# The order of a step in two attention stages: the third score tile, the selector copies, the value additions and the own part

**Trace summary.** How to read it: one execution, slowest core, us unless ns; L and a number is a source line. 1 busy time by engine, 2 the same in 40 slices (tenths; PEclk the granted TensorE clock), 3 DMA queues, 4 the chain that set the end, 5 groups by cost and what they waited for, 6 DMA issues and landing times.

```text
span 590.2 us, 8577 instructions; the slowest of 8 cores (582.6 to 590.2 us)
## 1 busy us (share of the span) xinstructions
PE 508.2 (86%) x2999; PEld 216.3 (37%) x2999; DVE 400.6 (68%) x1132; ACT 294.0 (50%) x678; POOL 72.4 (12%) x78
## 2 busy tenths in 40 slices
PE   8999999996979987898998779786778899787993
PEld 4533323232534541353222323333555422354321
DVE  7787899875569573469995457545555887657466
ACT  2798789885141414233778280611652442443640
POOL 6133000000160410060000001120001000100001
PEclk9879999998899997896999999978879799996998
DMA  8634767400000000044000000000000000000000
GB/s 217 177 99 113 205 77 95 109 1 2 0 1 1 1 1 1 0 108 107 1 2 1 1 1 0 2 0 2 1 0 2 1 1 1 1 0 2 0 1 18
DMA packets 21685, 19.96 MB, mean 34 GB/s; under 512 B 8811, under 2 KB 20843, under 8 KB 21259
## 3 DMA queue, kind: packets, MB, share of 16 engines
q1 hardware_dynamic: 21643, 19.42, 14.4%
HBM read 12.90 MB, written 6.51 MB: 33 GB/s over the span
## 4 chain that ended last, share of the span: by engine, by line
PE 45%; DVE 18%; ACT 8%; issue 3%; POOL 2%; DVEq 0%; POOLq 0%; ACTq 0%
PE pair L509 9%; DVE neg_t L2181 4%; PE pair L642 4%; PE pair L523 3%; PE heads_bank L1168 2%; PE heads_bank L1290 2%; PE pair L1078 2%; ACT prob_t L1514 2%; PE heads_bank L1172 2%; ACT arena L1718 2%; PE heads_bank L1195 2%; PE pair L1033 1%; PE heads_bank L829 1%; PE pair L681 1%; ACT arena L1325 1%
## 5 line engine op out<-in xcount | busy, mean ns | idle before, releaser
L2181 DVE TENSOR_REDUCE neg_t<-pair 128x1 f32<-128x512 f32 x167 | 106.5, 685 | 11.9 <-PE pair L793 8.8
L1438 ACT ACTIVATE prob_t<-pair 128x512 f32<-128x512 f32 x160 | 87.7, 610 | 12.9 <-PE pair L817 11.3
L1794 POOL TENSOR_TENSOR stat<-stat,minus_half 128x4 f32<-128x4 f32 (+1 forms) x24 | 27.1, 1130 | 450.1 <-DVE stat L2097 377.0
L642 PE MATMUL pair<-zeros_t 128*128 128x512 bf16 x264 | 66.1, 399 | 3.2 <-DVE neg_t L2181 2.5
L509 PE MATMUL pair<-xt,w_parts 64*128 64x512 f32 (+2 forms) x204 | 57.9, 686 | 7.9 <-ACT arena L1658 3.9
L2353 DVE TENSOR_TENSOR arena<-arena,pair 128x1024 f32<-128x1024 f32 (+1 forms) x38 | 44.5, 1190 | 25.8 <-PE pair L1078 24.7
L829 PE MATMUL heads_bank<-prob_t,arena 128*9 128x512 f32 x384 | 50.2, 595 | 4.0 <-ACT prob_t L1438 4.0
L817 PE MATMUL pair<-q_t,arena 64*128 64x512 bf16 x160 | 50.6, 383 | 2.9 <-ACT q_t L1325 0.6
L793 PE MATMUL pair<-arena 64*128 64x512 bf16 x140 | 43.5, 388 | 2.7 <-ACT prob_t L1438 2.0
L1325 ACT ACTIVATE xt<-pair 128x256 f32<-128x256 f32 x18 | 6.9, 385 | 71.4 <-PE pair L681 71.4
L642 PEld LDWEIGHTS pair<-zeros_t 128*128 128x128 bf16 x264 | 25.0, 101 | 34.9 <-issue 9.6
(11 more groups left out here) (414 smaller groups left out, 925.6 us busy)
## 6 DMA issues: line engine op xcount, KB each, us to landing
arena<-spread_rows SPq DMA_DIRECT2D x20, 192.0 KB, 3.6
skew<-kern SPq DMA_DIRECT2D x1, 2264.0 KB, 25.2
w_parts<-in_split SPq DMA_DIRECT2D x2, 1024.0 KB, 8.2
whole<-in_whole SPq DMA_DIRECT2D x1, 1866.5 KB, 10.4
spread_rows<-ahead SPq DMA_DIRECT2D x14, 128.0 KB, 2.6
scan_t<-skew SPq DMA_DIRECT2D x1, 1224.0 KB, 7.0
spread_rows<-ahead SPq DMA_DIRECT2D x6, 192.0 KB, 3.1
w_parts<-in_split SPq DMA_DIRECT2D x1, 960.0 KB, 10.4
```

Source lines behind the costliest of these rows:

```text
L642: pe.matmul(bank[:, 0:512], zeros_t[:, 0:P], zeros_t[:, :], start=True, stop=True)
L1438: act.activation(pb, pair.view_one(st, i, "e", jt, h), ACT.Exp).then_inc(*pair.free(st, i, "e", jt, h))
L1794: finish(pool, pool.tensor_tensor(L.stat[:, 3, a:b], L.stat[:, 2, a:b], minus_half[:, a:b], ALU.pow), rstd_ready, st, L.n, tag)
L2181: dve.tensor_reduce(neg_t[:, b, it, h:h + 1], ps, AX.X, ALU.max, negate=True).then_inc(*pair.free(st, i, "m", it, h))
```

**Old kernel.**

| what | number |
|---|---|
| time, median of 3 runs (lowest, highest) | 589.08 us (588.56, 592.24) |
| the profiled execution: its time, span of its slowest core | 592.36 us, 590.2 us |
| busy, share of the span: TensorE, VectorE, ScalarE, GpSimd | 86%, 68%, 50%, 12% |
| first attention, between units: from the turn at 33.97 us to the one at 126.08 us | 7 units |
| fourth stage, turns of the maxima | 273.77, 285.40, 298.93, 312.57 us |
| VectorE's waits for the value products, first stage | 2.2 us, 2 waits |
| ten selector copies on ScalarE, 79.4 to 108.8 us | 6.1 us |
| ScalarE's wait ahead of the second stage's first softmax exponential (169.12 us) | 8.98 us |

**Task.**

```python
h = _L0_tok_ref(x, ...)                           # first stage: 8 heads of 8 columns, two sources
h = h + _L0_attn_ref(_layernorm(h, axis=-1), ...) # second stage: sparse block
h = h + _L0_ffn_ref(_layernorm(h, axis=-1), ...)  # third
h = h + _L1_attn_ref(_layernorm(h, axis=-1), ...) # fourth stage

def _L0_tok_ref(...):
    def cross_attn(xcat):
        ...
        dots = jnp.einsum('bhid,bhjd->bhij', q, k) * scale
        attn = jax.nn.softmax(dots, axis=-1)
        out = jnp.einsum('bhij,bhjd->bhid', attn, v)
    ...

def _L1_attn_ref(x, w_qkv, w_proj, b_proj, temperature):
    ...
    attn = jnp.einsum('bhnd,bhmd->bhnm', q, k) * scale
    diag_mask = jnp.eye(N, dtype=attn.dtype) * jnp.asarray(-1000000000.0, attn.dtype)
    attn = attn - diag_mask                       # a token's own score is raised
    attn = jax.nn.softmax(attn / temperature[0], axis=-1)
    out = jnp.einsum('bhnm,bhmd->bhnd', attn, v)
```

**Change tried.** Four things are altered. In `ORDER` the turn (t) moves two places back, behind the third score tile and the third exponent tile. The ten selector copies leave ScalarE's steps of the first stage; they are made in four larger copies in the second stage, behind lane 1's squares, and TensorE waits for them ahead of the third stage instead of VectorE ahead of the second. VectorE's value additions of lane 1 come behind the third entry of a step's order instead of at its head. The own part of the fourth stage is made by GpSimd, in the same two operations, and VectorE waits for it where it adds it.

```diff
-            "tok": ("e0 m1 m2 e3 t m3 e2 m0 e1 w", "e0 m1 m2 e3 w m3 e2 o m0 e1", "e0 m1 m2 e3 s m3 e2 m0 e1 w", "e0 m1 m2 e3 w m3 e2 m0 e1"),
-            "l1": ("e0 m1 m2 e3 t m3 e2 m0 e1 w", "e0 m1 m2 e3 w m3 e2 o m0 e1", "c e0 m1 m2 e3 s m3 e2 m0 e1 w", "e0 m1 m2 e3 w m3 e2 m0 e1"),
+            "tok": ("e0 m1 m2 e3 m3 e2 t m0 e1 w", "e0 m1 m2 e3 w m3 e2 o m0 e1", "e0 m1 m2 e3 s m3 e2 m0 e1 w", "e0 m1 m2 e3 w m3 e2 m0 e1"),
+            "l1": ("e0 m1 m2 e3 m3 e2 t m0 e1 w", "e0 m1 m2 e3 w m3 e2 o m0 e1", "e0 m1 m2 e3 s m3 e2 m0 e1 w", "e0 m1 m2 e3 w m3 e2 m0 e1"),
...
-                for name, *strip_no in ORDER[st][step % 4]:
+                for at, (name, *strip_no) in enumerate(ORDER[st][step % 4]):
+                    if at == 3 and "l" in do and 0 <= step - LATER_STEP[st] < len(LATER[st]):
+                        do["l"](lanes[1], LATER[st][step - LATER_STEP[st]])
...
+                    pe.wait_ge(*set_a.at("sel"))
...
-                elif k - DOUBLINGS < len(SPREADS):
...
+            def spread_selectors():
+                copy(sel0[:, :, :].rearrange("p a (j d) -> p (a j) d", j=2), sel8s[:, 0:4].unsqueeze(2).broadcast_to([P, 4, 64]))
+                copy(sel1[:, :, :], sel8s[:, :].unsqueeze(2).broadcast_to([P, 8, P]))
+                copy(sel2[:, :, :], sel8s[:, :].unsqueeze(2).broadcast_to([P, 8, HID]))
+                copy(sel3[:, :, :], sel16s[:, :].unsqueeze(2).broadcast_to([P, 16, P])).then_inc(*set_a.inc("sel"))
...
                     i.then_inc(*act_rsp.inc(st, n, "square"))
+                    spread_selectors()
...
+            def own_part(st, i):
+                n, _, g = ATT[st][i]
+                L, S, mine = lanes[n], lanes[n].small, slice(4 * g, 4 * g + 4)
+                pool.wait_ge(*v_ready.at(st, n, 0))
+                pool.wait_ge(*act_rsp.at(st, i))
+                finish(pool, pool.tensor_tensor(S[:, 6, :, mine], S[:, 4, :, mine], S[:, 5, :, mine], ALU.subtract), p_step)
+                o = L.own[:, g, :, :].rearrange("p t (h d) -> p t h d", h=4)
+                pool.tensor_tensor(o, L.v[:, 0, :, 4 * g:4 * g + 4, :], S[:, 6, :, mine].unsqueeze(3).broadcast_to([P, NT, 4, 9]), ALU.mult)\
+                    .then_inc(*own_weighed.inc(st, i))
...
                     split(st, lanes[1], 0)
+                    for i in range(len(ATT[st])):
+                        own_part(st, i)
...
-                dve.wait_ge(*set_a.at("sel"))
...
-                def own_part(i):
-                    if st != "l1":
-                        return
...
-                    dve.wait_ge(*act_rsp.at(st, i))
...
+                        dve.wait_ge(*own_weighed.at(st, i))
                         finish(dve, dve.tensor_tensor(o, ps[:, :, :, 0:9], o, ALU.add), pair, st, i, "s")
...
-                run_schedule(st, dict(h=lambda L, what: later(st, L, what), m=maxima,
-                                      c=own_part, s=normalise, n=next_stage))
+                run_schedule(st, dict(l=lambda L, what: later(st, L, what), m=maxima,
+                                      s=normalise, n=next_stage))
```

More of the change, by code:

```diff
@@ L453, in audio_tower @@
         set_a = signal("set_a")
+        own_weighed = signal("own_weighed")
         set_p = signal("set_p")
@@ L542, in audio_tower @@
         POWER_STEP = 9
-        SPREADS = [(0, 0, 4), (1, 0, 4), (1, 4, 8), (2, 0, 3), (2, 3, 6), (2, 6, 8), (3, 0, 4), (3, 4, 8), (3, 8, 12), (3, 12, 16)]
         STACKS = {
@@ L2200, in maxima @@
                         finish(dve, dve.tensor_tensor(parts[2], left, parts[1], ALU.subtract), maxima_ready, st, i)
-                def own_part(i):
-                    if st != "l1":
-                        return
-                    n, _, g = units[i]
-                    L, S, mine = lanes[n], lanes[n].small, slice(4 * g, 4 * g + 4)
-                    dve.wait_ge(*act_rsp.at(st, i))
-                    step(dve.tensor_tensor(S[:, 6, :, mine], S[:, 4, :, mine], S[:, 5, :, mine], ALU.subtract))
-                    o = L.own[:, g, :, :].rearrange("p t (h d) -> p t h d", h=4)
-                    step(dve.tensor_tensor(o, L.v[:, 0, :, 4 * g:4 * g + 4, :], S[:, 6, :, mine].unsqueeze(3).broadcast_to([P, NT, 4, 9]), ALU.mult))
                 def normalise(i):
```

**Outcome.** The kernel now needs 0.53% more time.

The changed kernel takes 593.11 us (median of 20 executions, 590.32 to 622.21), the kernel before beside it 589.24 us (20 executions): ratio 1.0053, 95% interval 1.004 to 1.0066. It is half a per cent slower. The ratios, mean spans and counts of cores of this document, and the times said to be of the counted executions, leave out executions in which one die ran slower than the other.

The account below looks back on a forecast made before the run. VectorE was taken to set the pace in the first attention stage, TensorE and ScalarE close behind, and was busy 38.43 of 41 us in the fourth. Gains 3 + 1.5 + 2 + 1 = 7.5 us, a little lost: 582.5 us, range 576.5 to 588.5.

Parts of the forecast that it names:

- the third score tile ahead of the turn: First stage: a stored score tile saves about 0.45 of VectorE's 0.67 us waits in each of seven units, 3 us.
- The value additions: First stage: placed behind two maxima, they give back 1.5 us of the 2.2 us waited at a step's head.
- The selectors: 6.1 us of ScalarE; leaving the first stage earns about nothing, in a second-stage wait of 8.98 us they cost nothing.
- The own part: Fourth stage: out of VectorE's row of maxima, it saves 0.5 us with issue gaps in each of four units, 2 us.
- the new order: Fourth stage: perhaps 0.3 us more saved in each unit, 1 us.
- The way to the other side: Twelve units: later turn delays ScalarE's shifted-query copies, next exponent scores wait, 0.9 us a unit, near 593 us; slower 0.08.

Follow-up runs that it names:

- the delay added: Changed kernel with turn and value additions at their old places, plus nine idle VectorE reductions in the unit with lane 1's work; 595.34 us, ratio 1.0105.

**Why the prediction was wrong.**

The prediction was 582.5 us, faster by 1.1%, and named four gains. The kernel became half a per cent slower.

**The step that failed: the third score tile ahead of the turn.** The turn is the place in a unit where TensorE turns the row maxima and adds them to the queries; the change put it two places later, behind one more score tile and one more tile of exponent scores. The prediction read two waits of VectorE for scores, 0.48 and 0.19 us a unit, as what the turn holds up, and expected to win back 0.45 us in each of seven units, 3 us. In a steady unit the waits became 0.62 and 0.19 us, and the unit kept its 12.64 us. And in the units in which ScalarE has other work, the later turn lost time: with the turn alone put back to its old place in the changed kernel, the first stage's seven units took 92.3 us instead of 95.2 (92.1 in the kernel before). So the later turn, with 2.9 us, is the main cause of the measured outcome. The score tile that went ahead was worth little: behind the turn it had run beside an exponent tile, and between the turn and the next step's tiles 2.27 us became 1.97 (102.55 to 104.82 us before, 106.67 to 108.64 now, on core 2 of both traces).

The prediction also took VectorE for the engine that sets the pace in every unit of the stage. Its own rows of a steady stretch had TensorE and ScalarE slightly busier (27.52 and 27.46 us of 30, VectorE 27.15), and in the unit with lane 1's projections TensorE was busy for 15.42 of 16.24 us and VectorE for 12.34, so a wait of TensorE there lengthens the unit.

What the later turn cost was not looked at: all tiles share seven accumulator banks in turn, so moving the turn back two places gave it other banks, no longer those that the step ahead had used but one that ScalarE reads in the same step. TensorE then waited 1.4 us (1.37 to 1.59 by core) for ScalarE ahead of the turn, where ScalarE was busy copying the queries of lane 1, the core's second clip; with the turn placed one place later instead of two, the wait for the exponential went away and one of 0.9 to 1.1 us for the query copy took its place. No run gave the turn banks of its own at the later place; that the wait changes its reader with the place is the evidence for the banks. The Trainium skill, in "PSUM — Partial Sum Buffer", section "PSUM bank collisions raise a hardware error", says to guard the accumulator with semaphores by bank and quadrant (by bank as the simple version) and not by address. This kernel guards by bank: the turn waited for a reader whose data it has nothing to do with, 1.37 us on six of eight cores. No run here takes the guard away.

**The value additions.** VectorE's two additions of lane 1's values were moved from the head of a step to behind two reductions. The prediction counted 1.5 us back, from waits of 2.2 us ahead of them. They cost time instead: put back alone, they shortened the seven units by 1.4 us, and where the turn was already back, by 0.8. The 2.2 us were not lost to the additions. VectorE had no scores then either, and the additions filled idle time. In the changed kernel the first of them had its product at 53.41 us, VectorE stood idle until 54.04 us, and the addition began at 55.24, behind two reductions. There the additions take 0.4 us each between reductions and free their accumulator bank late, which TensorE waited for (0.5 us).

**The selectors**, copies that ScalarE now makes in the second stage instead of the first, were said to be worth about nothing in the first stage and to cost nothing in the second. With only turn and value additions put back, the first stage's units came out 0.6 us below the kernel before, so they were worth about that; in the second stage the exponentials began 4.70 us after them. The second part was right; the first had the size wrong, as 0.42 us came back in one unit that had only two of the ten copies.

**The own part**, two small operations of each unit of the fourth stage, went from VectorE to GpSimd. 2 us were expected, 0.5 us a unit. The last two units became 0.54 and 0.55 us shorter, and those of the kernel in which only the own part was moved became as short. The size in the unit was right; where the own part alone was moved, only part of it reached the end (ratio 0.998). The further 0.3 us a unit from the new order did not come. The Trainium skill, in "GPSIMD Engine Reference", section "1. Specifications", says that GpSimd's interface to the data memory is shared with VectorE, with contention where VectorE's instruction runs in a two-port mode or has two inputs there. The reductions, most of VectorE's work in the fourth stage, have one input, in the accumulators; their mean there is 685 ns before and 684 ns in the changed kernel, so no contention shows on them, which agrees.

**The way to the other side** in the prediction was also the turn and ScalarE, but by another path: that the next exponent scores would wait for ScalarE's copies of the shifted queries, 0.9 us in all twelve units. The wait is ahead of the turn, not behind it, and stands in three units, where ScalarE is loaded. That its time, near 593 us, lies beside the measured one is chance.

**The sum.** First stage +3.1 us (turn 2.9, value additions 0.8, selectors -0.6), fourth stage -1.6 (its three units, 39.1 to 37.5 us). Over all cores of the counted executions the mean span was 587.4 us; the kernel before, in 43 executions beside the experiments, had 584.7, so the mean core lost 2.6 us, and 1.1 us of it is in neither stage's units. The slowest core decides the time: its mean went from 587.2 to 590.9 us, 3.7 us. So about 1.0 us came from a wider spread of the cores, which the prediction did not consider at all.

**What to carry to other kernels.**

Where tiles go through a ring of accumulator banks, moving one tile in the order changes which reader each later tile waits for; count back the length of the ring from the moved tile, and see what that reader does at that time in every unit, not only in a steady one. A wait ahead of a small operation is a cost only if the engine had other work ready; if not, the operation was free where it stood, and moving it behind ready work makes it cost its full time. And a gain in one stage is to be looked for in the slowest core's end, not in the stage.

**What the runs showed of the hardware.**

The cores of one execution, with the same program, end up to 5 us apart, and the late ones have the lower granted clock. In the changed kernel's profile, cores 2 and 3 have their last turn of the fourth stage at 313.69 and 313.89 us, and end at 591.2 and 586.0 us. Their stretches behind it (the stretch, us; busy time and count of PE, PEld, DVE, ACT, POOL; granted clock as a share of 2.4 GHz, where 0.5 is the lower level, 1.2 GHz; DMA share; GB/s), core 2 and then core 3:

```profile
360.00:390.00 30.00, 24.42 (x109) 9.20 (x106) 14.70 (x38) 12.03 (x27) 3.94 (x4) 0.89 0.00 1
390.00:432.00 42.00, 30.86 (x252) 18.90 (x253) 23.89 (x60) 14.07 (x46) 3.37 (x2) 0.88 0.00 1
432.00:480.00 48.00, 40.97 (x302) 23.10 (x303) 32.98 (x116) 22.51 (x57) 2.05 (x2) 0.86 0.00 1
```

```profile
360.00:390.00 30.00, 23.91 (x118) 9.53 (x114) 15.71 (x40) 12.32 (x28) 3.94 (x4) 0.94 0.00 1
390.00:432.00 42.00, 28.60 (x255) 17.24 (x256) 23.75 (x60) 15.65 (x49) 3.38 (x2) 0.94 0.00 1
432.00:480.00 48.00, 41.56 (x317) 22.25 (x316) 35.61 (x118) 22.15 (x54) 2.05 (x2) 0.95 0.01 1
```

The same fillers (matmuls of zeros) and the transposes behind them, TensorE's timeline (start, us, engine, line, operation, tiles, count, idle before), core 2 and then core 3:

```profile
391.80 5.52 PE L644 MATMUL pair<-zeros_t 128*128 128x512 bf16 x17 [0.91 <-DVE rows L2285]
397.15 0.60 PE L684 MATMUL pair<-whole,ahead 128*128 128x128 f32 x4
```

```profile
390.08 4.06 PE L644 MATMUL pair<-zeros_t 128*128 128x512 bf16 x18 [0.69 <-DVE rows L2285]
394.58 0.65 PE L684 MATMUL pair<-whole,ahead 128*128 128x128 f32 x4 [0.44 <-DVE ahead L2604]
```

Core 2 had come 0.20 us earlier to the end of the fourth stage, begins these fillers 1.72 us later after a stretch at 0.89, and then needs 5.52 us for 17 of them where core 3 needs 4.06 for 18. Ahead of either run of fillers TensorE had stood idle, 0.91 and 0.69 us; the first filler of core 2 has no record, which accounts for about 0.2 us of its later start. The Trainium skill, in "TensorE: Matmul & The Clock Gate", section "What's actually happening", gives the clock two levels, 1.2 and 2.4 GHz; the shares between 0.5 and 1.00 agree with a mixture of those.

How often a core ends as late as core 2 here differs by kernel. A core over 4 us above its kernel's median core was found 20 times in 144 in the changed kernel, in 13 of 18 executions, and 9 times in 344 in the kernel before, in 8 of 43. With the turn alone put back it was 5 of 9 executions, which is why that kernel's median (592.25 us) stands so far above its mean core (584.96 us); with the value additions alone put back 4 of 10, with the turn one place later 3 of 10, with both back 2 of 8, with the delay added 1 of 6, with only the own part moved none of 10. These kernels differ by shifts of one to seven microseconds ahead of the later stages, so such shifts seem to change the odds of the slowest core by several microseconds; lateness alone does not, since the latest of them, the one with the delay, has few. The counts are small, and no run here tests it or shows which shift is a good one. Whether the 1.1 us that is in neither stage's units comes from the same source was not tested.
